# Layernorm statistics of the first 256 tokens spread over the partitions by a product on TensorE

## What was changed

For pair 0 alone, the statistics no longer pass through DRAM. VectorE multiplies the 128x128 identity by each of the four statistics columns (mean of tile 0, mean of tile 1, reciprocal deviation of tile 0 and of tile 1), which gives four diagonals of 128x128; one product of a 128x128 tile of ones with the 128x512 row of diagonals puts every statistic on all partitions, in PSUM; ScalarE copies it from there to `stat_rows`. The identity comes by a DMA of 64 KB between the loads of x and the first load of weights, the ones by a memset on GpSimd; both, and the diagonals, lie in buffers of the rotary step that are not yet in use. VectorE's order at the start is changed as well: of the first four `lower_weights` one stands ahead of the work on `xt` and three behind it, where three stood ahead and one behind. The counts of the stores of statistics that are waited for drop by the one that is gone. Pairs 1 to 15 are as before.

```diff
--- before.py
+++ after.py
@@ -99,7 +99,7 @@
     return pe.matmul(out, sta_lo, mov_hi, start=False, stop=last)
 
 
-def project_qkv(nc, x, x_cols, wqkv, wb, rope, early, wb_in, q_s, k_s, v_s, xt_s, stat_s):
+def project_qkv(nc, ident_d, x, x_cols, wqkv, wb, rope, early, wb_in, q_s, k_s, v_s, xt_s, stat_s):
     with ExitStack() as ctx:
         s = Scope(nc, ctx, "p1")
         STAGED = KT * WBW // QKVW
@@ -119,11 +119,15 @@
         by_cos = s.sb("by_cos", [P, 2, 2, PAIR], F32)
         by_sin = s.sb("by_sin", [P, 2, 2, PAIR], F32)
         rot = s.sb("rot", [P, 2, 2, PAIR], F32)
+        ident = by_sin[:, 0, 0, 0:P]
+        ones = rot[:, 0, 0, 0:P]
+        on_diagonal = by_cos[:, 0].rearrange("p s (i t) -> p s i t", t=P)
         f_hi = s.sb("f_hi", [P, 2, 2, PAIR], F32R)
         f_lo = s.sb("f_lo", [P, 2, 2, PAIR], F32R)
         v_t = s.sb("v", [P, 2, KVW], F32)
         qk = s.ps("qk", [P, TURNS, 2, PAIR])
         vp = s.ps("vp", [P, 2, 2, KVW])
+        spread = s.ps("spread", [P, 2, PAIR])
 
         waited = s.sem("waited")
         w_in = [s.sem(f"w_in{k}") for k in range(KT)]
@@ -138,6 +142,10 @@
         rstd_ok = s.sem("rstd_ok")
         stat_out = [s.sem("stat_out0"), s.sem("stat_out1")]
         stat_in = s.sem("stat_in")
+        ident_in = s.sem("ident_in")
+        ones_ok = s.sem("ones_ok")
+        diagonal_ok = s.sem("diagonal_ok")
+        spread_ok = s.sem("spread_ok")
         xc_ok = s.sem("xc_ok")
         xn_ok = s.sem("xn_ok")
         xh_ok = s.sem("xh_ok")
@@ -188,7 +196,7 @@
                                  stat[:, i, :]).then_inc(stat_out[i], 16)
                 wait_alone(sp, xn_ok, 2 * m, waited)
                 for i in range(2):
-                    wait_alone(sp, stat_out[i], 16 * m + 16, waited)
+                    wait_alone(sp, stat_out[i], 16 * m, waited)
                 sp.dma_start(stat_rows[:].rearrange("p t s -> p (t s)"),
                              stat_s[bass.ds(m, 1), :].rearrange("o c -> (o c)").partition_broadcast(P)
                              ).then_inc(stat_in, 16)
@@ -200,6 +208,7 @@
 
             load_x(0, 0)
             load_x(1, 1)
+            sp.dma_start(ident, ident_d).then_inc(ident_in, 16)
             load_weights(0)
             load_xt(0)
             load_weights(1)
@@ -266,6 +275,7 @@
         @block.gpsimd
         def _(pool):
             pool.memset(minus_half[:], -0.5).then_inc(mh_ok, 1)
+            pool.memset(ones, 1.0).then_inc(ones_ok, 1)
             pool.wait_ge(mh_ok, 1)
 
             def rstd_of(n, i):
@@ -336,19 +346,13 @@
                     act.wait_ge(f_out[at], stored(m, u, j))
                 act.activation(f_hi[:, at], rot[:, at], ACT.Copy).then_inc(fh_ok, 1)
 
-            def spread_first_stat():
-
-                for i in range(2):
-                    act.wait_ge(rstd_ok, i + 1)
-                    act.dma_start(stat_s[0:1, 2 * P * i:2 * P * (i + 1)].rearrange("o (p s) -> (o p) s", s=2),
-                                  stat[:, i, :]).then_inc(stat_out[i], 16)
-                for i in range(2):
-                    act.wait_ge(stat_out[i], 16)
-                act.dma_start(stat_rows[:].rearrange("p t s -> p (t s)"),
-                              stat_s[0:1, :].rearrange("o c -> (o c)").partition_broadcast(P)).then_inc(stat_in, 16)
+            def copy_spread_stat():
+
+                act.wait_ge(spread_ok, 1)
+                act.activation(stat_rows[:].rearrange("p t s -> p s t"), spread[:], ACT.Copy).then_inc(stat_in, 16)
 
             upper_weights(0)
-            spread_first_stat()
+            copy_spread_stat()
             for k in range(1, 3):
                 upper_weights(k)
             x_hi(0, 0)
@@ -382,6 +386,11 @@
                 pe.matmul(out, xt_hi[:, u, k, toks], w_lo[:, k, cols], start=False, stop=False, skip_group_check=True)
                 return pe.matmul(out, xt_lo[:, u, k, toks], w_hi[:, k, cols], start=False, stop=last,
                                  skip_group_check=True)
+
+            pe.wait_ge(ones_ok, 1)
+            pe.wait_ge(diagonal_ok, 4)
+            pe.matmul(spread[:].rearrange("p s t -> p (s t)"), ones, by_cos[:, 0].rearrange("p s t -> p (s t)"),
+                      start=True, stop=True).then_inc(spread_ok, 1)
 
             def first_products():
 
@@ -431,8 +440,8 @@
                 dve.wait_ge(x_in[i], 8 * (n - i) + 16)
                 for c in range(HID // BANK):
                     dve.bn_stats(bn[:, i, c, :], x_t[:, i, c * BANK:(c + 1) * BANK]).then_inc(bn_ok, 1)
-                if not before(n, 2):
-                    wait_alone(dve, stat_out[i], 8 * (n - i), waited)
+                if not before(n, 4):
+                    wait_alone(dve, stat_out[i], 8 * (n - i) - 16, waited)
                 wait_alone(dve, bn_ok, 2 * n + 2, waited)
                 dve.bn_aggr(stat[:, i, :], bn[:, i].rearrange("p c s -> p (c s)")).then_inc(agg_ok, 1)
 
@@ -469,11 +478,20 @@
 
             stats(0, 0)
             stats(1, 1)
-            for k in range(3):
-                lower_weights(k)
+            dve.wait_ge(ident_in, 16)
+            for part in range(2):
+                for i in range(2):
+                    if part == 0:
+                        dve.wait_ge(agg_ok, i + 1)
+                    else:
+                        dve.wait_ge(rstd_ok, i + 1)
+                    dve.tensor_scalar(on_diagonal[:, part, i, :], ident, stat[:, i, part:part + 1], None,
+                                      ALU.mult).then_inc(diagonal_ok, 1)
+            lower_weights(0)
             by_rstd(0)
             x_lo(0, 0)
-            lower_weights(3)
+            for k in range(1, 4):
+                lower_weights(k)
             stats(2, 0)
             stats(3, 1)
             for k in range(4, KT):
@@ -1657,7 +1675,7 @@
         s = Scope(nc, ctx, "p0")
         early = s.sb("early", [P, KT, WBW], F32)
         wb_in = [s.sem(f"wb_in{k}") for k in range(KT)]
-        project_qkv(nc, x, ins["x_cols"], ins["wqkv"], ins["wb"], ins["rope"], early, wb_in, q_s, k_s, v_s,
+        project_qkv(nc, ins["ident"], x, ins["x_cols"], ins["wqkv"], ins["wb"], ins["rope"], early, wb_in, q_s, k_s, v_s,
                     xt_s, stat_s)
         feed_forward(nc, x, ins["L0_ffn_b_base"], ins["lora_b"], ins["ident"], ins["iota"], early, wb_in, xt_s, r_s)
     attention(nc, q_s, k_s, v_s, ins["ident"], ins["masks"], o_s)
```

## The program it belongs to

```
def _layernorm(x, eps=1e-05):
    m = jnp.mean(x, axis=-1, keepdims=True)
    v = jnp.var(x, axis=-1, keepdims=True)
    return (x - m) / jnp.sqrt(v + eps)

x = hidden_states                       # (2, 2048, 1024), float32
xn = _layernorm(x)
x = x + attention(xn, Wq, Wk, Wv, Wo)   # 32 heads of 32, 8 KV heads, rotary, causal
      + ffn(xn, W_base, b_base, W_router, lora_A, lora_B)   # top 2 of 8 adapters
```

## Where the time went without the edit

| | us |
|---|---|
| time, median of 3 executions (lowest to highest) | 3352.17 (3350.36 to 3353.7) |
| the profiled execution's own time | 3353.76 |
| its span in the profile | 3352.0 |
| TensorE busy | 3258.8 (97% of the span) |
| VectorE busy | 2118.9 (63%) |
| GpSimd busy | 2111.9 (63%) |
| ScalarE busy | 1380.8 (41%) |
| mean granted TensorE clock | 0.987 of full speed |

### Profiler output for the unedited kernel

The page is one execution under the profiler, slowest core; times in us unless marked ns, Lnnn a source line. Parts: engine busy times, 40 slices in busy tenths (PEclk is TensorE's granted clock), DMA queues, the critical chain, the costliest instruction groups (busy, mean ns, idle before and its releaser), DMA issues. The chain is left out here.

```text
span 3352.0 us, 55978 instructions
## 1 busy us (share of the span) xinstructions
PE 3258.8 (97%) x20528; PEld 2368.1 (71%) x20528; DVE 2118.9 (63%) x4396; ACT 1380.8 (41%) x2650; POOL 2111.9 (63%) x772
## 2 busy tenths in 40 slices
PE   6999999999997999999999999999999999979999
PEld 6999999999997555555555555555555555548887
DVE  5566664322224888888888888888888888821111
ACT  2111111000000466666666666666666666650000
POOL 3455553211111689999999999999999999940000
PEclk9999999999998899999999999999999999989999
DMA  7777874444445231330432244033223303035664
GB/s 246 258 235 231 247 232 152 157 149 143 146 144 119 48 59 39 71 70 19 72 70 43 42 71 70 16 75 70 42 43 71 71 15 76 20 120 186 195 199 164
DMA packets 328611, 376.78 MB, mean 112 GB/s; under 512 B 64608, under 2 KB 243168, under 8 KB 326368
## 3 DMA queue, kind: packets, MB, share of 16 engines
q1 hardware_dynamic: 327984, 374.00, 40.7%
q10 hardware_dynamic: 432, 0.26, 0.0%
HBM read 226.27 MB, written 146.83 MB: 111 GB/s over the span
## 5 line engine op out<-in xcount | busy, mean ns | idle before, releaser
L1058 POOL TENSOR_TENSOR p_probs<-p_probs 128x2048 f32<-128x2048 f32 (+3 forms) x474 | 1755.9, 3712 | 158.8 <-PE p_o L1174 101.5
L1087 ACT ACTIVATE p_probs<-p_shared 128x512 f32<-128x512 f32 (+1 forms) x2240 | 1161.0, 591 | 546.1 <-PE p_shared L1157 352.3
L1228 DVE TENSOR_REDUCE p_mx<-p_shared 128x1 f32<-128x512 f32 x1536 | 965.1, 681 | 73.6 <-PE p_shared L1134 72.0
L1134 PE MATMUL p_shared<-p_k_st,p_q_st 96*128 96x512 f32 x1536 | 607.5, 416 | 2.3 <-DMA p_v_st<-v_rows 1.6
L1157 PE MATMUL p_shared<-p_q_st,p_k_st 98*128 98x512 f32 x1536 | 559.0, 408 | 1.0 <-DMA p_q_st<-p_m_lo 0.8
L1174 PE MATMUL p_o<-p_probs,p_v_st 128*32 128x512 f32 (+3 forms) x5120 | 551.3, 536 | 0.0
L1134 PEld LDWEIGHTS p_shared<-p_k_st,p_q_st 96*128 96x128 f32 x1536 | 290.8, 191 | 198.7 <-ACT p_probs L1087 49.5
L372 PE MATMUL p_qk<-p_xt_hi,p_w_hi 128*128 128x256 f32 x1280 | 359.7, 281 | 39.8 <-DVE p_xt_lo L451 37.3
L1157 PEld LDWEIGHTS p_shared<-p_q_st,p_k_st 98*128 98x128 f32 x1536 | 286.8, 190 | 136.2 <-ACT p_probs L1087 42.5
L1232 DVE CUSTOM_DVE_ANT_0 p_shared<-p_shared,p_hidden 128x384 f32<-128x384 f32 (+1 forms) x512 | 309.7, 646 | 79.0 <-PE p_shared L1140 76.7
L373 PE MATMUL p_qk<-p_xt_lo,p_w_hi 128*128 128x256 f32 x1280 | 359.2, 281 | 0.0
(11 more groups left out here) (102 smaller groups left out, 4273.7 us busy)
## 6 DMA issues: line engine op xcount, KB each, us to landing
p_q_st<-q_halves SPq DMA_DIRECT2D x384, 128.0 KB, 4.7
p_x<-in_L_attn_hidden_states SPq DMA_DIRECT2D x64, 512.0 KB, 3.9
p_xt<-in_x_cols SPq DMA_DIRECT2D x16, 1024.0 KB, 8.1
xt_halves<-p_xt_hi SPq DMA_DIRECT2D x32, 512.0 KB, 5.0
xt_halves<-p_xt_lo SPq DMA_DIRECT2D x32, 512.0 KB, 6.0
q_halves<-p_f_hi SPq DMA_DIRECT2D x64, 256.0 KB, 3.0
q_halves<-p_f_lo SPq DMA_DIRECT2D x64, 256.0 KB, 2.6
p_xt_hi<-xt_halves SPq DMA_DIRECT2D x32, 512.0 KB, 3.6
```

Of the source, the lines that this page charges most:

```text
L1058: pool.tensor_tensor(total, total, probs[:, place(g, t), :, q0:BANK], ALU.add).then_inc(add_ok, 1)
L1087: act.activation(out, src, ACT.Exp, scale=SM_SCALE).then_inc(p_ok, 1)
L1134: mm = pe.matmul(to, queries(h0), k_st[u][0:MROW, x * BANK:(x + 1) * BANK], start=True, stop=True)
L1228: ins = dve.tensor_reduce(mx[:, i % PER, h, x:x + 1], bank("max", g, n), AX.X, ALU.max)
```

## Expected

The start was taken as a chain of latencies, with TensorE the limit behind it. The subtraction starts 12.2 us earlier, of which 11 us were expected to arrive: 3352.2 - 11.2 = 3341.0 us, range 3336.5 to 3347.0 us.

## On the chip

Change in run time: -0.34%.

With the change the kernel takes 3341.25 us (median of 9 executions, 3338.28 to 3346.02), against 3352.41 us before (9 executions, 3350.36 to 3355.06): 11.2 us less. The ratio is 0.9966 with a 95% interval of 0.9958 to 0.9974. The profiled execution took 3338.28 us by itself, the lowest of the nine, with a span of 3336.5 us.

A forecast was written before the change was run, and what follows sets the result against it.

The forecast's parts named there:

- chain of latencies: Kernel start: latencies hold TensorE's first product until 32.29 us; without the way through DRAM it comes at about 20.0 us.
- about 11 of 12.2 us would reach the end: Whole kernel: of the 12.2 us by which pair 0's subtraction starts earlier, 11 us were expected to arrive.
- the loss on the way: Loading of pair 1: it moves up by only about 9 us, as VectorE reaches its statistics later; costs 0 to 2 us.
- The terms of the new chain: Pair 0's statistics: from 8.69 us, add 0.4 for diagonals, 0.5 to 2 for the product, 0.6 to 0.7 for the copy.
- The row: Pair 0's statistics, spread on all partitions and copied from PSUM, stand ready at 10.2 to 11.8 us.
- The product of the ones with the diagonals: TensorE at the start: 512 columns at the low clock, several passes allowed for, 0.5 to 2 us.
- The transfer of `xt`: Load for pair 0: lands at about 10.1 us, some tenths later behind the identity, and hardly limits.
- The order of the lower weights: VectorE at the start: lower weights 1 to 3, 1.76 us each, keep ahead of TensorE's over 4 us per slice.
- transfers bunch up after the earlier start: Strongest opposing case: TensorE's waits eat the gain and 6.8 us of waits (120 to 200 us) recur; 3359 us, no own chance.

## Afterwards

### Why the prediction was right, and where a step was off

The prediction said that the start of the kernel is a chain of latencies in front of an otherwise full TensorE, that the way of the statistics through DRAM is the part of it that the change removes, and that about 11 of 12.2 us would reach the end (its sum takes off 11.2): 3341.0 us. The measured time is 3341.25 us, against 3352.41 us before. That the two lie within 0.3 us is luck in part: the interval of the measured ratio is 5 us wide, and the loss on the way came from another place than was thought.

**The main cause is the earlier first product.** It starts at 20.34 us instead of 32.29 us, since the way of the statistics from the last reciprocal deviation to GpSimd's subtraction takes 3.4 us, and took 15.4 us through DRAM. That this sets the time, and not the changed order or the absent transfers, is shown by kernels that put the first product in between:

| kernel | first product, us | against before, us | median time against before in the same session, us |
|---|---|---|---|
| the change | 20.34 | -11.95 | -11.2 |
| the spread with the old order on VectorE | 23.59 | -8.70 | -8.0 |
| the change, the row delayed by eight more copies | 25.59 | -6.70 | -4.9 |
| the new order alone, statistics through DRAM | 32.68 | +0.39 | +2.7 (ratio 1.0005, 0.9996 to 1.0015: no difference) |

The time follows the start within some 2.3 us, which is about the scatter of these medians: the intervals of the ratios are 5 us wide and more. The attention's first product, in one profiled execution of each, lies 11.0, 9.1 and 7.9 us earlier than before in the first three, and 0.4 us later in the last.

**The terms of the new chain were close.** The row was forecast for 10.2 to 11.8 us and stood at 11.94 us, just past the upper end. The product of the ones with the diagonals was allowed 0.5 to 2 us and took 2.05 us. The Trainium skill, page "FP8 and Floating Point Precision", section "TensorE Precision Notes", says that a true FP32 product makes four passes through the array. The trace agrees roughly: products of 256 columns start 0.21 us apart at the start of the kernel, so by an estimate 512 columns take 0.4 us in one pass and 1.7 us in four, which lies nearer to the 2.05 us of the trace. The transfer of `xt` landed at about 11.2 us, behind the identity, and did not limit.

**The order of the lower weights was taken as harmless; it is worth about 3 us of start.** Lower weights are the lower halves of the eight slices of weights, which VectorE works out. The prediction asked only whether those of slices 1 to 3 would be late for TensorE, and they were not. What it did not see is what the old order would have cost with the early row: the spread with the old order starts the first product at 23.59 us, 3.25 us after the change. By an estimate, about half of that is plain waiting: the old order puts the third lower weight ahead of the work on `xt`, and its upper half was there only at 16.19 us. The other half, 1.7 us, comes because VectorE's lower weights fall beside GpSimd's subtraction: there one subtraction took 3.90 us instead of 2.39 and one lower weight 3.78 us instead of 1.76. With the statistics still through DRAM the new order alone gained nothing, as VectorE idled for 16 us anyway.

**The loss was sized well and put in the wrong place.** The prediction allowed 0 to 2 us lost because the loading of pair 1 moves up by only 9 us. It did move up by 9.0 us (the subtraction of pair 1 started at 53.30 us before and at 44.26 us after), but TensorE paused no longer ahead of pair 1 than before, 0.7 us. The waits that count are in the two pairs behind it: 0.8 us ahead of pair 2, 5.3 us within it and 3.7 us ahead of pair 3, where the kernel before had 1.8 us within pair 2 and 5.1 us ahead of pair 3. TensorE's waits from the first product to the end of the stage are 10.5 us in all, against 7.6, and of the 11.95 us of shift 10.24 us were left where the feed-forward stage begins. The waits go back to the eight loads of the feed-forward weights that SyncE issues in pair 1, ahead of that pair's stores: ScalarE then waits 21 us for a buffer to be stored, VectorE's rotary step stands 19 us behind ScalarE, and TensorE waits for VectorE (rows of the changed kernel, from the timelines of the four engines):

```profile
95.56 5.42 SPq L262 DMA_DIRECT2D p_early<-in_wb  x8
101.09 0.41 SPq L241 DMA_DIRECT2D q_halves<-p_f_hi  x1
...
115.39 0.63 ACT L347 ACTIVATE p_f_hi<-p_rot 128x512 fp32r<-128x512 f32 x1 [21.02 <-DMA q_halves<-p_f_lo]
116.05 0.69 DVE L477 TENSOR_TENSOR p_f_lo<-p_rot,p_f_hi 128x512 fp32r<-128x512 f32 x1 [19.18 <-ACT p_f_hi L347]
118.00 0.58 PE L376 MATMUL p_qk<-p_xt_hi,p_w_hi 128*128 128x256 f32 x1 [5.27 <-DVE p_by_sin L472]
```

With these loads moved to pairs 12 and 13, TensorE's waits fell to 1.9 us and the time to 3328.8 us. So in the changed kernel they come from these loads. The kernel before has the waits too, with ScalarE waiting 21.9 us at the same place behind the same loads; there the cause is read from the trace alone. What the prediction held against itself, that transfers bunch up after the earlier start and the waits occur a second time, did not come about. That the change itself made them 2.9 us longer is not shown: they differ from one kernel's profiled execution to the next, 9.8 us with the new order alone, where the first product is as late as before, and 6.9 us with the row delayed by eight copies.

What stays open: the waits grew by 2.9 us and the shift shrank by only 1.7 us. TensorE's timeline shows what gave the difference back, but not why. From 70 to 124 us of the kernel before, its products of 256 columns started 0.118 us apart (458 of them in 53.8 us); from 58 to 89 us of the changed kernel they started 0.113 us apart (273 in 30.8 us), with a granted clock of 1.00 in both. By an estimate, that is some 2.5 us over the 576 products of pairs 1 and 2, of which about 1.5 us went to the lower clock behind the wait of 5.3 us.

### What to carry to other kernels

Statistics of a few columns that are wanted equal on all partitions can be spread by a product of ones with diagonals: 3.4 us in all here, where a store and a broadcast load through DRAM took 15.4 us among the bulk loads of a starting kernel. Such a latency counted nearly in full here, as the limiting engine had not yet begun and was nearly full afterwards: the first product came 11.95 us earlier, and the time fell by 11.2 us. Check it in another kernel by delaying the same point by a known amount. When a row comes earlier, look again at what its two consumers then run beside: an order that cost nothing before can now be in the way. Look also for bulk loads that are issued ahead of stores on which the limiting engine waits: moving eight such loads took some 12 us more off, about as much as the change itself.

### What the runs showed of the hardware

VectorE and GpSimd took turns at the start of the kernel, in instructions that read both of their operands from SBUF. In the changed kernel the multiplication's first half took 3.38 us beside GpSimd's second subtraction, and its second half 1.21 us without it. With the spread kept and VectorE's old order put back, the pattern is an alternation: two subtractions of 2.37 us each and two lower weights of 1.76 us each, 8.3 us end to end, took 7.8 us, from 12.16 to 19.93 us. Side by side they would by an estimate have ended at about 17.95 us, since the last operand, the upper half of the third slice of weights, was there at 16.19 us. The Trainium skill, page "SBUF — State Buffer", section "Who interferes with whom", says that a VectorE instruction with two SBUF inputs contends with a GpSimd instruction that reads SBUF, that the contention is an exclusive lock, and that the order of issue decides which of the two is blocked. The 3.90 us of one subtraction and the 3.78 us of one lower weight agree: each is close to its own time plus most of the other engine's.

A wait of TensorE cost more than its length. After the wait of 5.27 us that ended at 118.00 us in the changed kernel, products of 256 columns started 0.21 us apart until 120.92 us, the lower of the two clock levels (1.2 GHz), and 0.11 to 0.12 us apart afterwards (2.4 GHz); the granted clock was 0.52 from 118 to 121 us and 1.00 from 121 to 134 us. The granted clock of the stretch from 100 to 160 us was 0.94, and 1.00 where the loads had been moved and TensorE did not wait there. By an estimate, half of 2.9 us, about 1.5 us, came on top of the wait. The kernel before has the same: after its wait of 5.05 us, products started 0.21 us apart from 143.85 to 149.19 us, and its granted clock from 100 to 160 us was 0.94 as well.
